# Two graph-attention layers: the four attentions of a quad behind the keys in one group, and another place for layer 1's weights

### What does this kernel compute?

```python
def attention(x, adj, Wq, bq, Wk, bk, Wv, bv):
    q, k, v = ((x @ W + b).reshape(128, 128, 8, 64) for W, b in ((Wq, bq), (Wk, bk), (Wv, bv)))
    s = einsum('bqhd,bkhd->bhqk', q, k) / 8 + where(adj == 0, -1e9, 0)
    return einsum('bhqk,bkhd->bqhd', softmax(s), v).reshape(128, 128, 512)

x = layernorm(x + attention(x, adj, *layer0) @ Wo + bo)
x = layernorm(x + attention(x, adj, *layer1))
```

### Which lines change?

The four attentions of a quad run one after the other behind the keys, in both layers, into PSUM banks 0 to 3, and the queries and the output projections come behind them. The high and low parts of the attention outputs (`at_hi`, `at_lo`) get four buffers in place of two. In layer 1 VectorE turns outputs 2 and 3 between the starts of the first two residuals, and SyncE sends output 2 ahead of the stores of results 0 and 1, output 3 behind them. The room for the two added pairs comes from `w_new`, which goes: layer 1's weights are copied at step 0 from their input to an internal tensor in device memory, loaded from there into layer 0's `w_lo` once that is no longer read, and split in place.

```diff
-        w_new = [sb(f"w_new{i}", [P, 2 * D]) for i in range(2)]
+        w_next = {n: nc.dram_tensor(f"w_next_{n}", (D, D), F32, kind="Internal").ap() for n in SECOND}
-        at_hi = [sb(f"at_hi{i}", [P, NC, NODES], F32R) for i in range(2)]
-        at_lo = [sb(f"at_lo{i}", [P, NC, NODES], F32R) for i in range(2)]
+        at_hi = [sb(f"at_hi{b}", [P, NC, NODES], F32R) for b in range(QB)]
+        at_lo = [sb(f"at_lo{b}", [P, NC, NODES], F32R) for b in range(QB)]
 # SyncE
+            def load_next(n, h):
+                sp.dma_start(w_lo[n[0]][:, 2 * h:2 * h + 2, :].bitcast(F32),
+                             w_next[n].rearrange("(c p) n -> p c n", p=P)[:, 2 * h:2 * h + 2, :]
+                             ).then_inc(w_next_in[h], 16)
...
                 if la == 1:
                     carry_attention(a, 0)
                     carry_attention(a, 1)
+                    carry_attention(a, 2)
                     finished(0)
                     finished(1)
-                    carry_attention(a, 2)
                     carry_attention(a, 3)
                     finished(2)
                     finished(3)
...
+                if s == 0:
+                    for n in SECOND:
+                        sp.dma_start(w_next[n], wts[n]).then_inc(w_next_out, 16)
 # TensorE, behind the keys
-                    pe.wait_ge(k_set, NC * s + 1)
-                    attend(a, 0, 0)
-                    pe.wait_ge(k_set, NC * s + 2)
-                    attend(a, 1, 1)
-                    pe.wait_ge(k_set, NC * s + 3)
-                    queries(par, 0, 2)
+                    for b in range(QB):
+                        pe.wait_ge(k_set, NC * s + b + 1)
+                        attend(a, b, b)
+                    if turn:
+                        pe.wait_ge(w_hi_set, 12)
+                        pe.wait_ge(w_lo_set, 12)
                 if la == 0:
-                    pe.wait_ge(k_set, NC * s + 4)
-                    project_out(a, 0, 3)
                     pe.wait_ge(at_lo_set, QB * a + 1)
-                    project_out(a, 1, 0)
+                    queries(par, 0, 0)
                     pe.wait_ge(at_lo_set, QB * a + 2)
-                    queries(par, 1, 1)
+                    project_out(a, 0, 1)
+                    pe.wait_ge(at_lo_set, QB * a + 3)
+                    project_out(a, 1, 2)
+                    pe.wait_ge(at_lo_set, QB * a + 4)
+                    queries(par, 1, 3)
                     pe.wait_ge(q_set, NC * s + 1)
-                    attend(a, 2, 2)
+                    queries(par, 2, 0)
                     pe.wait_ge(sum_set, QB * a + 1)
-                    attend(a, 3, 3)
+                    project_out(a, 2, 1)
                     pe.wait_ge(sum_set, QB * a + 2)
-                    queries(par, 2, 0)
+                    project_out(a, 3, 2)
                     pe.wait_ge(q_set, NC * s + 2)
-                    project_out(a, 2, 1)
-                    project_out(a, 3, 2)
-                    pe.wait_ge(at_lo_set, QB * a + 4)
                     queries(par, 3, 3)
                 if la == 1:
-                    pe.wait_ge(k_set, NC * s + 4)
-                    queries(par, 1, 3)
-                    pe.wait_ge(scaled_set, QB * al + 1)
-                    attend(a, 2, 0)
-                    pe.wait_ge(scaled_set, QB * al + 2)
-                    attend(a, 3, 1)
-                    pe.wait_ge(q_set, NC * s + 1)
-                    queries(par, 2, 2)
-                    pe.wait_ge(q_set, NC * s + 2)
-                    queries(par, 3, 3)
+                    for m in range(NC):
+                        pe.wait_ge(scaled_set, QB * al + m + 1)
+                        queries(par, m, m)
 # VectorE, layer 1
                     finish_start(0, None)
+                    turn_attention(a, 2)
                     finish_start(1, None)
+                    turn_attention(a, 3)
                     finish_end(0)
                     finish_end(1)
-                    turn_attention(a, 2)
-                    turn_attention(a, 3)
                     finish_start(2, None)
                     finish_start(3, None)
```

More of the change, by code:

```diff
@@ L91, in adj_resnorm_kernel @@
         w_in = [sem(f"w_in{i}") for i in range(8)]
-        w_new_in = [sem(f"w_new_in{i}") for i in range(2)]
+        w_next_out = sem("w_next_out")
+        w_next_in = [sem(f"w_next_in{i}") for i in range(2)]
         w_hi_set = sem("w_hi_set")
@@ L183, in load_raw @@
                     src = x1_feat[s - G, b].rearrange("p r k -> p (r k)")
-                    if isinstance(s, int) and s == LAST:
+                    if s == LAST:
                         sp.wait_ge(x1_feat_out[b % 2], 64 * 2 * G)
@@ L233, in step @@
                 nxt = None
-                if lp is not None and not (isinstance(s, int) and s == LAST):
-                    nxt = 1 if lp == 1 or (isinstance(s, int) and s == G - 1) else 0
+                if lp is not None and not (s == LAST):
+                    nxt = 1 if lp == 1 or (s == G - 1) else 0
                 def finished(b):
@@ L250, in step @@
                     turn_probs(a, 3)
-                if isinstance(s, int) and s == G - 1:
+                if s == G - 1:
+                    sp.wait_ge(w_next_out, 16 * 3)
                     sp.wait_ge(k_done, NC * G)
                     for h in range(2):
-                        load_weight("k1", h, w_new[h][:], w_new_in[h])
-                if isinstance(s, int) and s == G:
+                        load_next("k1", h)
+                if s == G:
                     sp.wait_ge(v_done, QB * G)
                     for h in range(2):
-                        sp.wait_ge(w_lo_set, 11 + h)
-                        load_weight("v1", h, w_new[h][:], w_new_in[h])
+                        load_next("v1", h)
                 if nxt is not None:
@@ L275, in step @@
                         finished(b)
-                if isinstance(s, int) and s == G - 1:
+                if s == G - 1:
                     sp.wait_ge(q_done, NC * G)
                     for h in range(2):
-                        sp.wait_ge(w_lo_set, 9 + h)
-                        load_weight("q1", h, w_new[h][:], w_new_in[h])
+                        load_next("q1", h)
+                if s == 0:
+                    for n in SECOND:
+                        sp.dma_start(w_next[n], wts[n]).then_inc(w_next_out, 16)
                 if lp is not None:
@@ L331, in project_out @@
                 pe.wait_ge(at_lo_set, QB * a + b + 1)
-                token_unit(ring[bank], lambda c: at_hi[b % 2][:, c, :], lambda c: at_lo[b % 2][:, c, :], "o", wo_done)
+                token_unit(ring[bank], lambda c: at_hi[b][:, c, :], lambda c: at_lo[b][:, c, :], "o", wo_done)
             def scores(s, b):
@@ L368, in step @@
                     return
-                first = isinstance(s, int) and s == 0
-                turn = isinstance(s, int) and s == G
+                first = s == 0
+                turn = s == G
                 pe.wait_ge(x_hi_set, QB * s + QB)
@@ L378, in step @@
                     keys(par, m, m)
-                if first or turn:
-                    pe.wait_ge(w_hi_set, 4 if first else 12)
-                    pe.wait_ge(w_lo_set, 4 if first else 12)
                 if la is None:
+                    pe.wait_ge(w_hi_set, 4)
+                    pe.wait_ge(w_lo_set, 4)
                     for m in range(NC):
@@ L424, in step @@
                     pe.wait_ge(w_lo_set, 6 if first else 14)
[L426 to L429, removed]
+                pe.wait_ge(q_set, NC * s + (3 if la == 0 else 1))
                 values(par, 0, 0)
@@ L441, in step @@
                 scores(s, 1)
-                if la is None:
-                    pe.wait_ge(q_set, NC * s + 2)
-                elif la == 0:
+                if la == 0:
                     pe.wait_ge(sum_set, QB * a + 3)
                 else:
-                    pe.wait_ge(scaled_set, QB * al + 4)
+                    pe.wait_ge(q_set, NC * s + 2)
                 values(par, 1, 1)
@@ L478, in second_high @@
             def second_high(i):
-                act.wait_ge(w_new_in[i % 2], 16 * (i // 2 + 1))
-                act.activation(half(w_hi[SECOND[i // 2][0]], i % 2), w_new[i % 2][:], ACT.Copy).then_inc(w_hi_set, 1)
+                n = SECOND[i // 2][0]
+                act.wait_ge(w_next_in[i % 2], 16 * (i // 2 + 1))
+                act.activation(half(w_hi[n], i % 2), half(w_lo[n], i % 2).bitcast(F32), ACT.Copy).then_inc(w_hi_set, 1)
             def keys_out(s, m, bank, layer):
@@ L519, in attention_high @@
                 act.wait_ge(att_done, QB * a + b + 1)
-                need(act, wo_done, QB * a + b - 1)
-                act.activation(at_hi[b % 2][:].rearrange("p c n -> p (c n)"), ring[bank][:], ACT.Copy
+                need(act, wo_done, QB * a + b - 3)
+                act.activation(at_hi[b][:].rearrange("p c n -> p (c n)"), ring[bank][:], ACT.Copy
                                ).then_inc(at_hi_set, 1)
```

(49 more changed lines are left out.)

### What did one profiled run look like?

One profiled execution on the slowest core, in us unless ns is written; L12 is line 12 of the kernel. 1 busy time (PEld: TensorE's weight loads), 2 busy tenths in 40 slices (PEclk: granted clock), 3 DMA queues, 4 the chain that ended last, 5 costly groups with the idle time before them and its releaser, 6 DMA issues.

```text
span 3214.6 us, 58516 instructions
## 1 busy us (share of the span) xinstructions
PE 3067.0 (95%) x18956; PEld 2519.0 (78%) x18956; DVE 1870.5 (58%) x7060; ACT 1570.5 (49%) x5135; POOL 1368.8 (43%) x1285
## 2 busy tenths in 40 slices
PE   8999999999999999999999989999999999999996
PEld 6888888888888888888877777777777777777775
DVE  4656565655656565656566565455555555655554
ACT  4445453535454444535353554555455455545543
POOL 3454554545454545455453333333333233333332
PEclk9999999999999999999999999999999999999998
DMA  4444444534444444444354444544455454444544
GB/s 140 122 121 124 126 126 113 136 108 132 117 121 119 119 124 121 124 126 128 110 158 125 138 139 131 141 136 125 139 138 141 129 142 137 133 136 131 148 123 118
DMA packets 410914, 414.58 MB, mean 129 GB/s; under 512 B 46064, under 2 KB 308464, under 8 KB 410608
## 3 DMA queue, kind: packets, MB, share of 16 engines
q1 hardware_dynamic: 409312, 410.17, 46.2%
q10 hardware_dynamic: 1296, 0.67, 0.1%
HBM read 142.22 MB, written 100.66 MB: 76 GB/s over the span
## 4 chain that ended last, share of the span: by engine, by line
PE 67%; SPq 8%; issue 8%; DVE 7%; POOL 4%; DMA 4%; ACT 1%; POOLq 0%; DVEq 0%
PE ring L307 30%; PE ring L315 27%; PE ps_score L342 6%; PE ring L353 5%; SPq L223 4%; DVE prob L626 3%; DMA prob_t<-x_bias 2%; SPq L207 2%; POOL rstd L820 2%; POOL xt_lo L803 2%; ACT prob L504 1%; DMA x_raw<-x_feat 1%; DVE stats L679 1%; DVE x_res L674 1%; DVE turned L644 1%
## 5 line engine op out<-in xcount | busy, mean ns | idle before, releaser
L504 ACT ACTIVATE prob<-prob,neg_max 128x128 f32<-128x128 f32 x2048 | 791.0, 389 | 254.1 <-DVE neg_max L626 254.1
L813 POOL TENSOR_TENSOR prob<-prob,inv_sum 128x512 f32<-128x512 f32 x512 | 522.9, 1042 | 668.9 <-DVE inv_sum L634 668.7
L492 ACT ACTIVATE q_all<-ring,bq_col 128x512 f32<-128x512 f32 x256 | 176.6, 690 | 900.2 <-PE ring L307 900.2
L820 POOL TENSOR_TENSOR rstd<-var_eps,minus_half 128x1 f32<-128x1 f32 x256 | 175.9, 687 | 875.7 <-DVE var_eps L683 875.6
L644 DVE STREAM_TRANSPOSE turned<-prob 128x512 f32<-128x512 f32 x512 | 343.6, 697 | 290.6 <-DMA prob_t<-turned 197.8
L626 DVE CUSTOM_DVE_ANT_0 prob<-ps_score,mask 128x128 f32<-128x128 f32 x2048 | 442.8, 286 | 70.4 <-PE ps_score L342 70.1
L803 POOL TENSOR_TENSOR xt_lo<-x_raw,xt_hi 128x512 fp32r<-128x512 f32 x254 | 338.5, 1344 | 273.4 <-DVE xt_hi L601 273.4
L315 PE MATMUL ring<-w_hi_v,xt_hi 128*128 128x512 f32 x1024 | 423.8, 414 | 0.0
L485 ACT ACTIVATE k_all<-ring,bk_col 128x512 f32<-128x512 f32 x256 | 306.8, 1199 | 234.9 <-PE ring L307 234.9
L307 PE MATMUL ring<-xt_hi,w_hi_q 128*128 128x512 f32 x1024 | 413.0, 403 | 0.0
L307 PE MATMUL ring<-xt_hi,w_hi_k 128*128 128x512 f32 x1024 | 399.2, 390 | 13.3 <-DVE w_lo_k L589 13.3
(11 more groups left out here) (66 smaller groups left out, 4608.0 us busy)
## 6 DMA issues: line engine op xcount, KB each, us to landing
prob_t<-turned SPq DMA_DIRECT2D x1024, 128.0 KB, 2.7
x_res<-x_tok SPq DMA_DIRECT2D x256, 256.0 KB, 3.0
x_raw<-x_feat SPq DMA_DIRECT2D x254, 256.0 KB, 3.1
x_feat<-x_turned SPq DMA_DIRECT2D x512, 64.0 KB, 2.1
x_tok<-x_bias SPq DMA_DIRECT2D x128, 256.0 KB, 2.3
prob_t<-x_bias SPq DMA_DIRECT2D x512, 64.0 KB, 2.1
out<-x SPq DMA_DIRECT2D x128, 256.0 KB, 2.6
prob<-w_k SPq DMA_DIRECT2D x2, 512.0 KB, 6.3
```

The source lines that it names most:

```text
L492: act.activation(q_all[:, m, :], ring[bank][:], ACT.Identity, bias=bq_col[layer][:, m:m + 1]).then_inc(q_set, 1)
L504: last = act.activation(prob[b][:, i, n, :], prob[b][:, i, n, :], ACT.Exp, bias=neg_max[b][:, i, n:n + 1], scale=-1.0, accum_out=row_sum[b ...
L813: pool.tensor_tensor(prob[b][:, i], prob[b][:, i], inv_sum[b][:, i, :].unsqueeze(2).to_broadcast([P, NC, NODES]), ALU.mult).then_inc(norm_ ...
L820: pool.tensor_tensor(rstd[b][:], var_eps[b][:], minus_half[:], ALU.pow).then_inc(rstd_set, 1)
```

### How fast was the old version?

| | before |
|---|---|
| time, median of 3 | 3211.42 us (3207.7 to 3211.94) |
| profiled execution, time / span | 3216.35 us / 3214.6 us |
| PE busy | 3067.0 us, 95% of the span |
| DVE / ACT / POOL busy | 1870.5 / 1570.5 / 1368.8 us |
| mean granted TensorE clock | 0.973 |
| one wait at the turn of the layers (PE, keys, L307, for w_lo_k of L589) | 13.3 us, once |

### What happened to the run time?

The kernel now needs 2.9% less time.

The changed kernel takes 3117.84 us (median of 4, 3112.84 to 3125.35) against 3211.68 us (median of 4): ratio 0.9711, 95% interval 0.9687 to 0.9736. In the profiled executions the span fell from 3214.6 to 3123.5 us, by 91.1 us.

What follows compares the result with a forecast made beforehand. TensorE was taken as always busy in layer 0, and in layer 1 as losing time to waits for VectorE's masking and a lower clock. Gains of 100, 8 and 10 us sum to 118 us: 3093 us, range 3030 to 3155.

Steps and rivals of the forecast that it cites:

- The chain: Layer 1: late attentions 2 and 3 delay output 3's transfer, last residual sum, masking and third graph's scores; 4.05 us idle.
- layer 1's step: Layer 1: wait falls to about 1.5 us, clock loss from 2.2 to 0.7; 3.1 us in each of 32 steps, 100 us.
- Layer 0: Layer 0: same matmuls, one change less between narrow and wide per step, an estimated 0.25 us each, 8 us.
- The turn of the layers: Between layers 0 and 1: most of the 13.3 us wait shown in the table goes, 10 us.
- The way to slower: Attention 3 waits 1.2 us for graph 3's probabilities in 64 steps, chain gains nothing: 3290 us; chance of slower 0.05.

### Why was the prediction right?

**The forecast and the main cause.** 3093 us was forecast, 118 us of gain; 3117.84 us was measured, 94 us of gain, inside the range. The main cause is not the grouping of the attentions that names the change. It is that in layer 1 VectorE turns attention outputs 2 and 3 earlier and SyncE sends output 2 ahead of the stores. With only those two orders put back the kernel took 3204.89 us, 87 us more than the changed kernel and 0.9980 of the time before (interval 0.9966 to 0.9994), and a layer-1 step was at 46.74 us, against 46.76 before and 44.40 in the changed kernel. With those kept and only TensorE's old order of layer 1 put back, ScalarE's with it, it took 3127.14 us (0.9741).

**The chain was right in its end and wrong in its start.** The prediction said that scores wait for masking, masking for the last residual sum, and that for output 3's transfer. That is so: with output 3 also sent ahead of the stores the kernel took 3028.98 us, TensorE's waits for masking fell from 65.9 to 5.2 us and a layer-1 step from 44.40 to 41.46 us. But the prediction began the chain with attentions 2 and 3 coming behind two query units. In the kernel before, output 2 was ready 3.1 us before VectorE turned it (1985.49 against 1988.54 us in the step read), and VectorE was at the second residual and the norms of results 0 and 1 in between. With the attentions moved but the old orders on VectorE and SyncE, output 2 only lay longer, 9.3 us on the average in place of 3.35, and was turned no earlier in its step.

**The term that was mis-sized is layer 1's step.** 3.1 us a step in 32 steps were forecast, 100 us. Measured in the two profiled executions: 2.36 us in each of 30 steps, and 76.3 us from the start of step 33 to the end. TensorE's idleness was to fall from 3.1 us a step to 1.5 and the clock's loss from 2.2 to 0.7. The changed kernel is idle 34.04 of 700 us in layer 1, which is 2.2 us of a step of 44.40, and loses about 2% of 42.2 us, 0.8 us, to the clock; so the idleness is what was mis-sized. Its first part came near the forecast: over 30 steps the last residual sum stood 1.7 us earlier (2 were forecast), and the wait of the third graph's scores fell from 3.06 to 1.69 us. What the estimate left out is a second wait. Masking a graph takes VectorE 8 x 0.21 us, about 1.69; once the third graph's scores run at full clock they take 1.16 us, and the fourth graph's scores wait the other 0.53 us. That second wait grew from 0.23 to 0.46 us a step. Chance has a part in these figures: steps scatter from 42.5 to 47.7 us, and in one execution of a variant with the same layer 1 a step took 43.90 us. Both profiled executions lie above their medians (3216.35 and 3125.35 us against 3211.68 and 3117.84), so that their difference is near that of the medians all the same.

**Layer 0, right.** 8 us forecast from one change less between narrow and wide matmuls per step; 9.7 us measured in 31 steps. 26 of them went from 52.19 to 51.81 us, 0.38 us less, and five took up to 0.7 us longer than that. The forecast's 0.25 us was an estimate without a row beside it. With one of the four attentions put behind the first output projection, so that a step has two groups again, a layer-0 step took 52.19 us.

**The turn of the layers: right in size by luck, from the wrong row.** 10 us were forecast from a wait of 13.3 us for `w_lo_k`. That wait lies at the start of the kernel, where the first weights are split, and it stayed (15.3 us). The turn did have a wait, of 5.60 us before the attentions, where TensorE's wait for layer 1's query weights stood ahead of them; the change moves it behind them, and the step fell from 59.61 to 51.81 us, the length of a layer-0 step. The 7.8 us are this wait, some 1.7 us that the two attentions behind it lost (they took 3.68 us, at a granted clock of 0.50, in place of 1.97), and the 0.38 us of one group less. The line numbers tell the start from the turn: line 589 splits layer 0's weights, line 595 layer 1's. The lines of that turn in the kernel before:

```profile
1684.89 2.00 ACT L480 ACTIVATE w_hi_q<-w_new 128x1024 fp32r<-128x1024 f32 x2
1685.98 3.43 DVE L595 TENSOR_TENSOR w_lo_q<-w_new,w_hi_q 128x1024 fp32r<-128x1024 f32 x2 [3.51 <-ACT w_hi_q L480]
...
1689.51 3.68 PE L353 MATMUL ring<-prob_t,v 128*64 128x128 f32 x32 [5.60 <-issue]
```

**The way to slower hardly opened.** TensorE was to wait 1.2 us for graph 3's probabilities in 64 steps. In the changed kernel's profile the waits put down to these transfers are 3.4 us, in two places, both in the last step, which only finishes; the kernel before has 4.8 us there. In layer 0 the four attentions lasted longer in five of 31 steps, by up to 0.7 us and 1.8 us in all; what they waited for the profile does not name.

**Open.** The start up to the first key matmul and step 0 took 2.6 us more; the start ranged from 12.94 to 15.27 us among kernels that do the same there, so this is not put down to the change. VectorE's and SyncE's orders were put back together; what each is worth alone was not tried. Nor is it settled what TensorE's grouping does in layer 1: it brought 9.3 us where the other orders were new, by medians whose intervals overlap. Where they were old it seems to have cost some 12 us, an estimate: up to the start of step 33 that trace is 16.6 us shorter than the one of the kernel before, while the medians differ by 4.7.

### What carries over to other kernels?

Before moving work on the busiest engine, look at when its result is ready and when the next engine in the chain takes it: where it lies waiting, the order of that engine, or of the one that issues the transfers, is the thing to change. What counts is how early in the step the result is taken, not how long it lies: in the changed kernel output 2 lies 5.4 us on the average, longer than the 3.35 before, and is still turned 3.8 us earlier. Transfers that a chain waits for belong ahead of stores that nobody waits for: in this kernel moving the four issues of output 3 ahead of two stores, and of the two loads between and behind them, was worth another 89 us (3117.84 to 3028.98). A wait found in a whole-span list has to be placed in time before it is credited to a stage.

### What did the runs show of the hardware?

An idleness of 4 us cost TensorE more than its length here, one of 1.4 us did not. Around the wait of 4.05 us in the kernel before, the granted clock went so (stretch, its length, busy time of PE, PEld, DVE, ACT and POOL, then clock, DMA share and GB/s):

```profile
1999.00:2003.00 4.00, 0.04 (x1) 0.00 (x0) 3.49 (x22) 0.87 (x5) 0.80 (x1) 1.00 0.45 112
2003.00:2006.80 3.80, 3.44 (x33) 2.98 (x33) 3.17 (x31) 3.80 (x20) 2.00 (x2) 0.61 0.42 160
2006.80:2010.30 3.50, 3.50 (x10) 2.79 (x9) 3.48 (x26) 3.50 (x20) 0.05 (x2) 0.50 0.00 0
2010.30:2014.00 3.70, 3.70 (x17) 3.04 (x16) 1.55 (x4) 2.14 (x11) 2.81 (x3) 0.95 0.56 125
```

After it the engine ran for several microseconds at 0.50, the lower of the two levels (1.2 GHz), where wide matmuls started 0.42 to 0.43 us apart, and 0.22 to 0.23 us apart once the clock was back at 1.00:

```profile
2007.38 0.63 PE L315 MATMUL ring<-w_lo_v,xt_hi 128*128 128x512 f32 x1
2007.80 0.63 PE L315 MATMUL ring<-w_hi_v,xt_lo 128*128 128x512 f32 x1
...
2010.74 0.39 PE L315 MATMUL ring<-w_hi_v,xt_hi 128*128 128x512 f32 x1
2010.97 0.39 PE L315 MATMUL ring<-w_lo_v,xt_hi 128*128 128x512 f32 x1
```

The Trainium skill, in "TensorE: Matmul & The Clock Gate", section "Wait — 56ns, not 53.3ns?", gives 426.7 ns for 512 columns at the lower level; the trace agrees (0.42 to 0.43 us). After the wait of 1.36 us in the changed kernel the clock stayed at 1.00:

```profile
1890.00:1896.00 6.00, 4.11 (x41) 3.24 (x40) 5.37 (x51) 5.24 (x26) 2.04 (x2) 1.00 0.52 166
1896.00:1900.10 4.10, 4.10 (x20) 3.38 (x19) 2.94 (x21) 4.10 (x22) 1.18 (x2) 1.00 0.00 1
```

So shortening a wait paid twice here. With output 3 also sent ahead of the stores, TensorE was idle only 0.3 us of a layer-1 step and its clock stayed at 1.00; the step took 41.46 us on average, 5.30 less than before, though the kernel before was idle only 3.1 us of each. One group of narrow matmuls less is in that too, some 0.4 us by layer 0's figure.
